# Eight fills of passes over zeros between TensorE's calls of the last two units

### Which function is being tuned?

```python
for i in range(DEPTH):                                  # 6
    x = attn_layer(shift_tokens(x), Wqkv[i], ...) + x   # l2norm of q and k, rotary tables, local softmax, @ Wo
    x = ffn_layer(shift_tokens(x), ...) + x             # layernorm, @ W1, a * gelu(gate), @ W2
...
x = L0_attn_x
x = x + _layernorm(_L0_attn_ref(_layernorm(x), ...))
x = x + _layernorm(_L0_ffn_ref(_layernorm(x), ...))     # the six layers are in here
```

### What was edited?

In the last part of TensorE's order eight calls of `fill_last` are put in, of 15, 8, 4, 3, 13, 4, 8 and 4 passes, 59 in all. A pass is a matmul of 128 rows over 256 columns of bf16 zeros, written to `wide_ps`, whose result nobody reads. Each call first waits until both halves of all scores have been lowered. Nothing else changes, on any engine.

```diff
--- before.py
+++ after.py
@@ -705,6 +705,12 @@
                     last = mm(turn_ps[:, i * P:(i + 1) * P], rotated[:, u % 2, side, at:at + P], ident_f[:, :], start=True,
                               stop=True, is_transpose=True)
                 last.then_inc(turned[side][half], 1)
+
+            def fill_last(times):
+
+                for done in lowered:
+                    pe.wait_ge(done, UNITS)
+                keep_busy(wide_ps, times)
 
             def scores(u, half):
 
@@ -1074,21 +1080,29 @@
                 mix_near(22)
                 turn_output(21)
                 mix(22)
+                fill_last(15)
                 unify(22)
+                fill_last(8)
                 ff_turn(22)
                 mix_near(23)
+                fill_last(4)
                 ff_turn_back(22)
                 mix(23)
                 ff_up(22, 0)
                 ff_up(22, 1)
                 unify(23)
                 ff_down_of(22)
+                fill_last(3)
                 ff_turn(23)
                 turn_output(22)
+                fill_last(13)
                 ff_turn_back(23)
+                fill_last(4)
                 ff_up(23, 0)
                 ff_up(23, 1)
+                fill_last(8)
                 ff_down_of(23)
+                fill_last(4)
                 turn_output(23)
 
             first_steps()
```

### What does the profiler show before the change?

One profiled execution on the slowest core, in us unless ns is written; L12 is line 12 of the kernel. 1 busy time (PEld: TensorE's weight loads), 2 busy tenths in 40 slices (PEclk: granted clock), 3 DMA queues, 4 the chain that ended last, 5 costly groups with the idle time before them and its releaser, 6 DMA issues.

```text
span 501.6 us, 18388 instructions; the slowest of 8 cores (494.9 to 501.6 us)
## 1 busy us (share of the span) xinstructions
PE 447.2 (89%) x7172; PEld 313.1 (62%) x7172; DVE 399.4 (80%) x726; ACT 338.4 (67%) x643; POOL 348.4 (69%) x501
## 2 busy tenths in 40 slices
PE   6889984988989999999999999899998999978683
PEld 4555533456657676677667676667667666766572
DVE  3689778788888898889888898789888898784513
ACT  2166653657868787877888878787887788757231
POOL 4100348888788988898889898788989778875201
PEclk8899996889999999999999999999999999997768
DMA  5920030011103232323323232223322141010200
GB/s 124 240 67 1 2 137 1 7 34 44 39 14 87 43 83 75 95 51 86 80 65 107 54 87 74 56 64 106 85 62 75 39 129 25 18 44 5 66 22 11
DMA packets 25029, 31.43 MB, mean 63 GB/s; under 512 B 4720, under 2 KB 15728, under 8 KB 24944
## 3 DMA queue, kind: packets, MB, share of 16 engines
q1 hardware_dynamic: 24176, 29.53, 22.3%
q10 hardware_dynamic: 768, 0.72, 0.6%
HBM read 18.18 MB, written 0.26 MB: 37 GB/s over the span
## 4 chain that ended last, share of the span: by engine, by line
PE 31%; POOL 18%; issue 15%; DVE 8%; SPq 6%; DMA 5%; ACT 2%; POOLq 0%; DVEq 0%; ACTq 0%
PE quad L667 6%; POOL area L1683 6%; PE quad L756 5%; POOL area L1692 5%; DMA band<-probs_t 4%; PE rest L813 4%; PE rest L705 4%; PE rest L681 4%; SPq L368 3%; POOL area L1698 3%; PE rest L734 2%; PE quad L850 2%; DVE probs_t L2174 2%; SPq L372 2%; PE rest L865 1%
## 5 line engine op out<-in xcount | busy, mean ns | idle before, releaser
L1683 POOL TENSOR_TENSOR area<-area 128x512 f32<-128x512 f32 x96 | 120.5, 1274 | 9.4 <-DVE area L2121 7.0
L1692 POOL TENSOR_TENSOR area<-area,rnorm 128x512 f32<-128x512 f32 x96 | 99.2, 1045 | 3.7 <-POOL rnorm L1656 0.4
L667 PE MATMUL quad<-w_qkv_sb,shifted 128*128 128x512 f32 x192 | 97.3, 611 | 0.8 <-DVE area L2121 0.5
L705 PEld LDWEIGHTS rest<-ident_f,area 128*128 128x128 f32 x384 | 43.9, 144 | 46.4 <-issue 31.6
L2136 DVE TENSOR_TENSOR area<-quad,table 128x512 f32<-128x512 f32 x96 | 64.9, 680 | 5.2 <-ACT area L1235 5.0
L705 PE MATMUL rest<-ident_f,area 128*128 128x128 f32 x384 | 61.8, 285 | 7.9 <-ACT k_t L1272 5.3
L2121 DVE TENSOR_TENSOR area<-quad,table 128x512 f32<-128x512 f32 x96 | 65.0, 680 | 0.1
L1235 ACT ACTIVATE area<-quad 128x512 f32<-128x512 f32 x96 | 55.9, 595 | 11.0 <-PE quad L667 10.5
L756 PE MATMUL quad<-band,v_sb 64*64 64x64 f32 (+1 forms) x1536 | 50.9, 252 | 12.6 <-DMA band<-probs_t 8.6
L2104 DVE TENSOR_REDUCE sumsq<-area 128x16 f32<-128x1024 f32 x48 | 58.1, 1213 | 1.7 <-ACT area L1235 0.4
L1698 POOL TENSOR_TENSOR area<-area,row_inv 128x1024 f32<-128x1024 f32 x24 | 45.7, 1903 | 13.7 <-DVE row_inv L2166 13.6
(11 more groups left out here) (142 smaller groups left out, 819.2 us busy)
## 6 DMA issues: line engine op xcount, KB each, us to landing
band<-probs_t SPq DMA_DIRECT2D x170, 64.0 KB, 2.0
w_qkv_sb<-in_w_qkv SPq DMA_DIRECT2D x18, 512.0 KB, 4.6
w_o_sb<-in_w_o SPq DMA_DIRECT2D x6, 512.0 KB, 5.1
w_sb<-in_w SPq DMA_DIRECT2D x6, 341.0 KB, 5.6
w_sb<-in_w SPq DMA_DIRECT2D x6, 192.0 KB, 5.2
scales_sb<-in_scales SPq DMA_DIRECT2D x6, 128.0 KB, 4.4
band<-probs_t ACTq DMA_DIRECT2D x10, 64.0 KB, 2.3
area<-in_qk_pad SPq DMA_DIRECT2D x2, 256.0 KB, 5.3
```

The source lines that it names most:

```text
L667: mm(unit_ps[side][half], shifted[:, seq, tile * P:(tile + 1) * P], w_qkv_sb[:, layer % 2, at:at + CHUNK], start=True, stop=True).then_inc ...
L705: last = mm(turn_ps[:, i * P:(i + 1) * P], rotated[:, u % 2, side, at:at + P], ident_f[:, :], start=True, stop=True, is_transpose=True)
L1683: tt(rotated[:, u % 2, side, at], rotated[:, u % 2, side, at], by_sin[:, side, at], ALU.add)\
L1692: tt(unit, unit, rnorm[:, side, heads].unsqueeze(2).broadcast_to([P, CHUNK_HEADS, HEAD_DIM]), ALU.mult)\
```

### What were the times without the change?

| | us |
|---|---|
| time, median of 3 runs | 501.39 (500.75 to 510.11) |
| the profiled execution, its own time | 503.42 |
| its span, slowest core (core 3) | 501.6 |
| spans of the 8 cores | 494.9 to 501.6 |
| granted TensorE clock, mean of a core | 0.951 to 0.965 |

### What was expected?

The prediction took the kernel's end to be bound by one serial chain across engines, with TensorE slow at half clock. Gains of 0.9, 1.3, 0.7 and 0.7 us summed to 3.6 us, giving 497.8 us, range 494.8 to 501.2.

### Did it help?

New time over old: 0.9932, so faster.

| | before | with the fills |
|---|---|---|
| time, median of 20 runs | 504.69 us | 501.31 us |
| ratio of the comparison, 95% interval | | 0.9932 (0.9905 to 0.996) |
| profiled execution, its own time | 503.42 us | 502.61 us |
| its span, slowest core | 501.6 us (core 3) | 500.8 us (core 0) |
| spans of the 8 cores | 494.9 to 501.6 us | 489.5 to 500.8 us |

The change makes the kernel 0.7% faster, about 3.4 us; the interval lies clear of 1 and within 2%. The time of before is now the median of 20 runs, 3.3 us above that of the first three; the ratio leaves disturbed runs out.

What follows compares the result with a forecast made beforehand.

Steps and rivals of the forecast that it cites:

- The cause of the gain: Last two units: passes over zeros fill TensorE's idle gaps, so products on the chain run at full instead of half clock.
- The first fill: Ahead of unit 22's projection: cannot undo the clock's fall but brings it back sooner, about 0.9 us net.
- No second fall: After the first fill the gaps are filled, so the clock stays up: 1.3, 0.7 and about 0.7 us off later steps.
- The sum of 3.6 us: Gains at unit 22's projection and first product and unit 23's projection and mixing, all on the chain, total 3.6 us.
- The waits cost nothing: At the fill calls: each wait is for something long past, so it costs nothing.
- The way to a slower kernel: Slowest core's clock stays low, 59 passes overfill gaps by some 3 us: 504.5 us; slower by over 2% given 0.02.
- The predicted time: Whole kernel: 497.8 us, range 494.8 to 501.2 us; within 2% given 0.96.

### Why the forecast had the change right and the time wrong

**The cause of the gain: right, and shown.** The forecast was that TensorE's clock falls to half (1.2 of 2.4 GHz) in the idle gaps of the last two units, that passes over zeros in the gaps hold it up, and that the products behind them, which lie on the chain, run twice as fast. Over the eight cores, the end of the kernel from the last score product on took 35.3 us before and 31.6 us after, and the time at half clock in it went from 19.0 to 6.0 us. With the waits of the fills alone, and no passes, it was 36.6 us with 20.4 us at half clock; with passes of 16 instead of 256 columns 34.4 us with 15.9 us. So the main cause is that the passes fill the gaps: the waits alone do nothing for the clock, and instructions that leave the gaps mostly open do little. The thin passes had fewer columns and less busy time at once, so which of the two counts stays open. The whole kernel became 0.7% faster, a ratio of 0.9932 (0.9905 to 0.996), where the forecast's 497.8 over 501.39 us was 0.9928.

How the clock fell can be read in the trace of the kernel before. Stretches of its slowest core, core 3 (length, busy time by engine, PEclk):

```profile
478.00:480.00 2.00, 1.19 (x44) 1.03 (x47) 0.48 (x2) 1.83 (x3) 0.34 (x2) 1.00 0.00 0
480.00:482.00 2.00, 1.26 (x32) 0.95 (x30) 0.41 (x1) 0.46 (x1) 0.44 (x1) 0.71 0.04 8
482.00:484.00 2.00, 2.00 (x42) 1.94 (x39) 0.00 (x0) 0.56 (x1) 0.00 (x0) 0.50 0.00 0
```

and TensorE's timeline there (start, us, instructions, idle time before them):

```profile
478.61 0.33 PE L823 MATMUL rest<-ident_f,ff_x 128*128 128x128 f32 x1 [1.04 <-ACT ff_x L1325]
...
481.03 0.45 PE L831 MATMUL rest<-ident_f,ff_xs 128*128 128x128 f32 x1 [0.74 <-DVE ff_xs L2201]
```

TensorE stood idle for 0.81 of the 2 us from 478 us on, in gaps of 1.04 us and less; the clock was still full then, fell at 480.8 us, and was at half when the engine had work without a pause again. The price is paid by the work behind a gap: unit 22's first product took 2.93 us there, and 1.59 us once the gaps were filled. Unit 22's projection met an earlier fall, at 470.6 us, behind a gap of 2.57 us that the change leaves open; the first fill does not prevent that fall. The Trainium skill, page "TensorE: Matmul & The Clock Gate", section "Why this matters for your kernels", warns of idle gaps between bursts of matmuls as what brings the half rate back. The trace agrees in kind, but the page has longer gaps in mind: here gaps of 1.04 and 0.74 us were enough for the fall at 480.8 us, and the measurement decides.

**The first fill: right in kind, its gain put too high.** It was put at 0.9 us net, since the clock is already low when it starts and comes back sooner. On the mean of the cores unit 22's projection started 1.0 us later after the last product ahead of it, and took 2.0 us in place of 3.7 us: together 4.4 us against 5.1 us in the kernel before, 0.7 us less. With that fill alone left out the end took 32.2 us against 31.6 us, 0.6 us more, of which 0.2 us come from a single core. The fill ran at half clock in part: on the slowest core its 15 passes took 2.47 us, and 8 passes at full clock take 1.04 us.

**No second fall: right. The sum of 3.6 us: right in total by luck, as its terms were read on one core.** With the change every core had at most one low stretch of 6.8 us in the end, until its last product was done. The sum was 0.9 us for unit 22's projection, 1.3 us for its first feed-forward product, 0.7 us for unit 23's projection and 0.7 us for unit 23's mixing with the values. All four were read on core 3. Over the eight cores, from the start of each step to the start of the next, they gave 0.7, 0.9, 0.4 and 0.9 us, 2.9 us together. The products of unit 23's feed-forward stood in the sum at nothing, since the first of them ran at full clock on core 3 (1.59 us). On the four cores whose unit 23 projection was fast it took 2.90 to 2.93 us; on core 1 of the kernel before:

```profile
480.25 1.95 PE L813 MATMUL rest<-att_t,w_o_sb 128*128 128x128 f32 x16
...
486.51 2.93 PE L850 MATMUL quad<-ff_xn,w_sb 128*128 128x128 f32 x12 [0.55 <-ACT ff_xn L1335]
```

These two products gave 0.7 and 0.3 us on the mean, and the stretch ahead of the first fill took 0.2 us back, for 3.7 us in all. The fills around unit 22 alone gave 2.8 us, those around unit 23 alone 1.2 us.

**The waits cost nothing: right only with passes behind them.** Where both ran at full clock, unit 23 went from its first product to its second in 2.55 us before and 2.55 us after (493.07 to 495.62 us, and 485.39 to 487.94 us on the same core). But with the passes gone and the waits left, the idle time ahead of unit 22's turn grew from 1.04 to 1.25 us and ahead of unit 23's from 0.37 to 0.57 us, on all eight cores. Why the waits alone cost this was not tried.

**The way to a slower kernel: its condition was not met.** It was that the clock stays low and all 59 passes overfill their gaps by 3 us. Only the first fill ran below full clock. That overfilling costs as much as was feared is shown with twice the passes: 35.0 us for the end, 3.3 us more, with only 5.1 us of it at half clock.

**The predicted time, the step that failed: the level from which the gain was taken off.** The range of 494.8 to 501.2 us was set around 501.39 us, a median of three runs, less 3.6 us. The measured time is 501.31 us, 0.1 us above it, because the kernel before has a median of 504.69 us over 20 runs: 3.3 us from the level that the range took as given, as much as the change itself. The level moves in code that the change doesn't touch. Over the 64 cores of eight traced executions of this kernel and its variants, the last score product, ahead of the first fill, ends between 453.3 and 466.9 us. It goes with the time at half clock up to there: the 19 cores with 17 us at half clock end their scores at 457.3 us on the mean, the 5 cores with 31 us at 465.5 us. The time measured is that of the slowest of eight such cores. That points to the clock, but it is a correlation (0.79) that no run isolates, so the cause of the level's spread stays open. In the profiled executions this spread hid much of the gain: the end was 3.7 us shorter on the mean, but the scores ended 1.7 us later (462.0 against 460.3 us), so the mean span fell by 2.0 us and that of the slowest core by 0.8 us.

### What carries over to other kernels?

Where the overlap of units runs out and TensorE waits for other engines between short products, look at the granted clock of the products behind the gaps; passes over zeros into a PSUM bank that nobody reads any more, each group about as long as its gap, gave 3.7 us of a 35 us end here, while twice as many gave back 3.3 us. Judge such a change by the stretch that it acts on, over all cores: the spans of the slowest cores differed by 0.8 us, the stretch by 3.7 us. Read such gains on all cores too: the products that ran at half clock on one core ran at full clock on the next. And give a predicted time the spread of the kernel's own level, beside that of the change.

### What was not expected of the hardware?

- Waits that had long been fulfilled lengthened an idle gap by 0.2 us (1.04 to 1.25 us, 0.37 to 0.57 us) on all eight cores when nothing followed them in the gap. With passes behind them nothing of it can be seen: 1.04 us from unit 22's projection to its turn, as before.
- Which product meets the half clock differs from core to core in one execution of one program: unit 23's projection took 1.95 us on four cores of the kernel before and 2.66 to 2.74 us on the others, and unit 23's first feed-forward product 2.90 to 2.93 us on the first four and 1.59 to 1.73 us on the others.
- With passes of 16 columns, 0.57 us for 15 of them, there was somewhat less half clock in the end, 15.9 against 19.0 us before. It is one execution of each, and single cores reach from 11.0 to 19.9 and from 15.4 to 23.7 us, so this is not shown beyond chance.
- One low stretch of 6.8 us stays in the end of seven of eight cores with the change. On the slowest it begins in the 2.81 us gap ahead of unit 21's second feed-forward product, where no fill was put.
